# New step orders and a new dealing of the PSUM banks in a four-block kernel that is woven from static step lists

**Trace summary.** The page is one execution under the profiler, slowest core; times in us unless marked ns, Lnnn a source line. Parts: engine busy times, 40 slices in busy tenths (PEclk is TensorE's granted clock), DMA queues, the critical chain, the costliest instruction groups (busy, mean ns, idle before and its releaser), DMA issues.

```text
span 178.7 us, 4402 instructions; the slowest of 8 cores (177.0 to 178.7 us)
## 1 busy us (share of the span) xinstructions
PE 161.2 (90%) x1435; PEld 136.0 (76%) x1435; DVE 134.4 (75%) x512; ACT 118.0 (66%) x454; POOL 70.7 (40%) x146
## 2 busy tenths in 40 slices
PE   4899999999999999999899988798998999684993
PEld 3789999998899988699777867585866888562561
DVE  1357773986798989878788876667997789899851
ACT  4004988876776798734379999639999993412642
POOL 1211397383752335523333222450521344445920
PEclk9999999996999999999999999999999999955555
DMA  3999887000000000000000000000000000000002
GB/s 57 263 289 257 233 236 252 11 0 0 4 2 4 0 2 5 0 4 0 0 0 4 2 0 5 0 0 4 0 2 4 0 5 0 0 0 0 0 4 59
DMA packets 5917, 7.63 MB, mean 43 GB/s; under 512 B 515, under 2 KB 4920, under 8 KB 5768
## 3 DMA queue, kind: packets, MB, share of 16 engines
q1 hardware_dynamic: 5896, 7.36, 14.9%
HBM read 7.09 MB, written 0.26 MB: 41 GB/s over the span
## 4 chain that ended last, share of the span: by engine, by line
PE 62%; DVE 14%; ACT 13%; POOL 3%; issue 3%; DMA 2%; SPq 1%; DVEq 0%; ACTq 0%
PE bank L949 9%; ACT space L866 7%; PE bank L993 5%; PE bank L985 5%; PE bank L1002 4%; PE bank L963 4%; PE bank L1019 4%; PE bank L1008 4%; PE bank L968 3%; PE bank L927 3%; PE bank L933 3%; PE bank L941 3%; PE bank L1151 3%; ACT space L872 3%; DMA x_res<-in_x 2%
## 5 line engine op out<-in xcount | busy, mean ns | idle before, releaser
L651 POOL TENSOR_TENSOR rstd<-veps,half 128x1 f32<-128x1 f32 x24 | 13.2, 548 | 40.2 <-DVE veps L1249 27.1
L702 POOL TENSOR_TENSOR space<-space,frinv 128x256 f32<-128x256 f32 x32 | 19.2, 612 | 17.9 <-DVE frinv L1289 17.6
L812 ACT ACTIVATE space<-bank,fnegmax 128x128 f32<-128x128 f32 x64 | 22.8, 376 | 3.9 <-DVE fnegmax L1284 3.7
L866 ACT ACTIVATE space<-bank,negmax 128x128 f32<-128x128 f32 x64 | 23.1, 404 | 0.0
L837 ACT ACTIVATE mhid<-bank,col 128x128 f32<-128x128 f32 x48 | 14.0, 370 | 8.8 <-PE bank L963 8.7
L949 PE MATMUL bank<-mhT,w_qkv 128*128 128x128 f32 x128 | 17.7, 288 | 0.0
L949 PEld LDWEIGHTS bank<-mhT,w_qkv 128*128 128x128 f32 x128 | 16.4, 203 | 0.3 <-issue 0.2
L866 ACT ACTIVATION_READ_ACCUMULATOR space<-bank,negmax 128x1 f32 x64 | 15.6, 244 | 0.0
L823 ACT ACTIVATE space<-bank 128x256 f32<-128x256 f32 x16 | 5.8, 387 | 14.6 <-PE bank L949 14.5
L963 PE MATMUL bank<-mhT,w_up 128*128 128x128 f32 x96 | 14.8, 286 | 0.5 <-issue 0.5
L818 ACT ACTIVATE space<-bank 128x256 f32<-128x256 f32 x32 | 11.0, 392 | 5.5 <-PE bank L1002 5.5
(11 more groups left out here) (175 smaller groups left out, 433.3 us busy)
## 6 DMA issues: line engine op xcount, KB each, us to landing
w_qkv<-in_w_qkv SPq DMA_DIRECT2D x1, 1152.0 KB, 8.4
w_mod<-in_w_mod SPq DMA_DIRECT2D x1, 896.0 KB, 13.9
w_up<-in_w_up SPq DMA_DIRECT2D x1, 768.0 KB, 9.0
w_down<-in_w_down SPq DMA_DIRECT2D x1, 768.0 KB, 10.9
w_out<-in_L_cond_W_out SPq DMA_DIRECT2D x1, 512.0 KB, 11.8
w_l<-in_w_l SPq DMA_DIRECT2D x2, 256.0 KB, 8.8
w_raw<-in_w SPq DMA_DIRECT2D x1, 512.0 KB, 7.1
adj<-in_mask_BxSxSx_ik SPq DMA_DIRECT2D x1, 440.0 KB
```

What stands on the lines that cost most here:

```text
L651: pool.tensor_tensor(w[g].rstd[:, stat, 0:n], w[g].veps[:, stat, 0:n], half[:, 0:n], ALU.pow).then_inc(rstd_ready.of(g), 1)
L702: pool.tensor_tensor(p, p, wide(w[g].frinv[:, u, :], D), ALU.mult).then_inc(fnormed.of(g), 1)
L812: ins = act.activation(w[g].fprobs[:, u % NP, b, :], P.bank(("S", u))[:, tok(b)], ACT.Exp, bias=w[g].fnegmax[:, u, b:b + 1], accum_out=w[g ...
L866: ins = act.activation(w[g].probs[:, u % NP, i, :], P.bank(("A", u))[:, tok(i)], ACT.Exp, bias=w[g].negmax[:, u, i:i + 1], accum_out=w[g]. ...
```

**Timings so far.**

- time, median of 3 runs: 180.57 us (179.56 to 180.8)
- the profiled execution's own time: 180.82 us
- its span on the slowest core (core 1): 178.7 us; the other cores 177.0 to 178.2 us
- busy on core 1: TensorE, VectorE, ScalarE, GpSimd: 161.2, 134.4, 118.0, 70.7 us
- granted TensorE clock, mean of the span: 0.928 on core 1, 0.942 to 0.952 on the others
- chain that ended last: TensorE 62%, VectorE 14%, ScalarE 13%, GpSimd 3%

**Reference program.**

```python
# L0: DiT block, 16 heads of 64, MLP 512
mod = silu(c) @ W_mod + b_mod                       # 6 vectors of 128: shift, scale, gate, twice
x = x + g_msa * attention(modulate(layernorm(x), sh_msa, sc_msa))      # q,k,v of 1024, W_out 1024x128
x = x + g_mlp * (gelu(modulate(layernorm(x), sh_mlp, sc_mlp) @ W1 + b1) @ W2 + b2)
# L1: rmsnorm, FiLM (2 x 2 vectors of cond @ film_w + b), 1 head of 128, MLP 512
x = x + softmax(Q K^T * D**-0.5) V @ proj_w + proj_b
x = x + gelu(h @ mlp_w1 + mlp_b1) @ mlp_w2 + mlp_b2
# L2: layernorm, 6 vectors of cond @ W_ada + b, 16 heads of 8, MLP 512
x = x + gate1 * (attention(...) @ Wo + bo)
x = x + gate2 * (gelu(...) @ W2 + b2)
# L3: graph attention of every token over the first 20, in two directions, 16 heads of 8
self_feat = concat(x, q) @ W_self.T + b_self
w = softmax(where(cond_adj > 0, q k^T / sqrt(8), NEG) + label_bias)    # 20 keys
output = self_feat + sum over d of (w @ kv) @ Wout[d] + bout[d]
return x + relu(output)
```

**Modification.** All four strings and BANK_OF are replaced. No step is added or taken away, and each step's instructions stay. The core of the diff (TensorE's string in full, of the others and of BANK_OF the first lines):

```diff
@@ -180,39 +180,39 @@
 ORDERS = {
     "PE": (
-        "eAADeBADBBeACADCBDBDAADAsDDADDADAABCDADDABAADeACDCDBDDCABBAABDDCACDDABADCAAsDDABDAeDABADeDADCBCeeDDC"
-        "DADCAADABABCDAMMBMCABJCMJsCMCJBMMJBJMJCBMJBBMCJBMCBMCBJCBCJBBBCJMsJCJMCJCeBCJCJMBCMBJBJCMBCJJMMJCCMJ"
-        "BJCKMJCMJKMLLSKSKSMSMLSKLVSSVLKKVKSLLVKKSSLKVKKLVLKSKLSSLVVKLKLVKVLSKKLKLSLKLSSSVKLVVLKKLLTSTSLTSSTL"
-        "TUUVTUSSTTVbUTVVbUTbUUTTbTUVTbVUVTUTbTVbTUUUTTVUTbVUVTUTfTUbfUUcfcUffUUfcUUbcddcfcdfdddccbcdfcbddcff"
-        "cddfdbcfd"
+        "ACAADBsDABDBACDDeCADDAADABADABDDBDADAADBADCBeBDDAAeDADAACDCADCDADADDADAsAABDDDAAAADCBCDDCCABDsABADAD"
+        "BDBCCDMACACMBMBBCJeCJBBMCeJBJJMJJBCBJMCMCBMCMBsCJJMBBeJCBJJCeBMBMeMJCJCBMCeCBMJBCBMCJBJMCBMCMJJJCMCJ"
+        "BJKCMKJJKSCMMLKLKMSSKKMLVSSLLSKLVVKVLVSKSLKLSVSVSKKLLKSLKSLKLLVKSKLVKVLKSKLLSVVKLVSLSKSLKLKSTLTSTSLT"
+        "TUVUTTUTUVSSbUVTbTUTUUbTTbVVVUTVbbUVUUTbUbTVTUTTVTVUTffUTfUUUTTUfUUUcUfcfbcddfccccddddccbbcfdfdbcdcb"
+        "dfdfdfcdf"
     ),
...
     "DVE": (
-        "AABsBADBDDAADBBCAAADDDADACAADDDCBDDADABADDACBDBACeACADDDBBDCeADAAAACCDAABDeeBDDsACDDADDDBDDCAAADDeCC"
...
+        "AAsCBADBDDCBDACAADDDAADADBAADDBBDAADADAADBDADBCDCCDAeDDBDAADADADABeAAAACDDsDDAADDDBABAeACCADCseABDDA"
...
 BANK_OF = (
-    "3024567130625143765105247635170621745032614276501742530274162507341364560713245761032145204510413072"
...
+    "3021456731460721543076302547310564270165435742105736402576401236246357206345720163052470517402351476"
...
```

More of the change, by code:

```diff
@@ L188 @@
+        "BDBCCDMACACMBMBBCJeCJBBMCeJBJJMJJBCBJMCMCBMCMBsCJJMBBeJCBJJCeBMBMeMJCJCBMCeCBMJBCBMCJBJMCBMCMJJJCMCJ"
+        "BJKCMKJJKSCMMLKLKMSSKKMLVSSLLSKLVVKVLVSKSLKLSVSVSKKLLKSLKSLKLLVKSKLVKVLKSKLLSVVKLVSLSKSLKLKSTLTSTSLT"
+        "TUVUTTUTUVSSbUVTbTUTUUbTTbVVVUTVbbUVUUTbUbTVTUTTVTVUTffUTfUUUTTUfUUUcUfcfbcddfccccddddccbbcfdfdbcdcb"
+        "dfdfdfcdf"
     ),
     "DVE": (
-        "AABsBADBDDAADBBCAAADDDADACAADDDCBDDADABADDACBDBACeACADDDBBDCeADAAAACCDAABDeeBDDsACDDADDDBDDCAAADDeCC"
-        "BAAeDBAAeDMCMAMMBAJCBJBMsBMJeMJJCCCBMJMBJCMBBJMBCCJCBBBJCCCBJCMBBJMCBsMJJCJMeCCJBJBMBJCJCMJMJBCCCMBK"
@@ L192 @@
-        "MJCMJKJJSKCKSLSMLLMMKMSVKSLSVKLVKKSSKSLLVLKLKKVLKLVSKSSSKVLVKVLLKKLKSLVLKSLLSSLKLKKSKLTLSLSSTLTVVVST"
-        "SUTUTVSbUVTTTTbUVVbUTVUTTbbVUUTVVTTUTVbUUTUTUbTVUbTUTVUTUfTfUbfbcUUUUfUcfcfUcdfdccdccdfddcbddcfcfddb"
-        "fcdcbffdd"
+        "AAsCBADBDDCBDACAADDDAADADBAADDBBDAADADAADBDADBCDCCDAeDDBDAADADADABeAAAACDDsDDAADDDBABAeACCADCseABDDA"
+        "BCeDBCBDMCeABMCMAJCCBJCCJMJBMBCJJeeBJBJMCJBMCBBBJMMCCBJCMCBJMsJMBJBMBBCMCJJBCMeMBCJCBJCJMJBJMCCJJCCM"
+        "BKMCKJMJKSKCMLSLSMMMKKLLSVSKLVSSVKKLVVLKSSLKLKKLLKLKVSSSLLSKVVKLLKKSLKVSVKKKVLLLSLLKSSKSTLSLTSLVSVTU"
@@ L195 @@
+        "TTUTUVUTSTSTTVbUVTVbVUUbUVTTbbVbUTVVUbUTUUbTTTUTTVTVTTUfUfUfUbUTUfUfcUUUcfcdfcdcfdbbcdccdcdcddfbdcdf"
+        "cbfddfcfd"
     ),
     "ACT": (
[L197 to L200, removed]
@@ L201 @@
-        "ddbcdfcdf"
+        "AABDDCDADAADCDADCDAABADBAADsBDADADABABDABDBADDCBCADDADeCAeDeDDAABAACADCCADDADeDDAADDAABABDACBAeDCBeB"
+        "AAACJeBJCeJCDCDCBBBDDMMMMBJJMMMMBBCMCBMJJCBJBCJCCJJBBCJJBJCMBMMCJMMCCJBCBBBMCBJBCCJCCJMMCCJBBJJJCCMM"
+        "KJMJSKMMLKMSKKMSVLLVSKKLVLSSKLLKVSSVLLSKLKSLKSKKKLSLLSKVLVKSKSLSLVKKVVVLKSLKKKLSVKLSLLVTSLTsTTTSSLUV"
+        "TUUSUVUSTTbTTTUTbVTUVUTbbbTbUVUTUVTTbVsUUVUVVTUTVUfbUfUTTUUUfTfTUceUcUdcdffddccfbccddcccbfbdfdcsddbd"
+        "fffbdccdf"
     ),
     "POOL": (
-        "AABBAADBAAADCCBCDCCDABDsCCADDADDABAADDssDDADDADDAADeDABAADBBDCeBBeAeDBAACDDABADADeCDDDDCDeDABCDBDADA"
@@ L205 @@
[L205 to L208, removed]
+        "AsAAAABDBDCDDDCDADDADAAADDCABsDAAADCAAAADDDBDCDCDDBDDBACeADBADeAAADDBADABAeDsBBBDABDeADCDDDAAACDDCBD"
+        "BCeeABAMBBAMeCCBBAACJBCCJJJJMCCMCBJMCJJMCeBBMMJJBCBJMJMCMJJBMBCCBBMBJMMCMCMMJJBCCBJCBCBBCJJCJJJJJCMB"
@@ L209 @@
+        "MKKMCKKCSCLLKLLMMKLSSKSSKMMSSLLSLVKVKVSVLSSKKVLKKVKSSKLLSLVVLLLKVLKVVKKKLLSLKSKSSLKKLSTSLTeLSTVVLTTT"
+        "TTSSUUVVSsbUUVUTTUbVUbUUbUTTUVTUbVbTVbVTUVbUTUVTVUTTUUUTffUfTUTTTUcbUcfUfcfcddddcbcfdbfbccdcbcddfddd"
+        "cfcffcdfd"
     ),
@@ L211 @@
 BANK_OF = (
-    "3024567130625143765105247635170621745032614276501742530274162507341364560713245761032145204510413072"
-    "4516320476120354761245706135703625410376520375604125637454170264715230647123056427130564713052736451"
-    "0273640273516273462513467031472640275063457260314257604257602341574156023764753163450734561234506174"
-    "62107354673214053672150367412053741605327416027456102435760241576401526370152463"
+    "3021456731460721543076302547310564270165435742105736402576401236246357206345720163052470517402351476"
+    "0351724607534162371503715037164203574125704610762354701264351672415603721450367251403672540361725430"
+    "1724305160471653271067201647012674506345713046572104572310457263156301472056275036271053405364503627"
+    "36570214750136457023167204567321045672103465723465102374102637542615340726513476"
 )
```

**Outcome.** New time over old: 1.0247, so slower.

The changed kernel takes 184.94 us, median of 6 runs (183.95 to 188.84), against 180.53 us before (6 runs): 4.4 us longer, a ratio of 1.0247 with a 95% interval of 1.0174 to 1.0321. The ratio leaves out two slow executions (188.84 and 184.74 us), in which a core or one half of the chip took longer than the rest at a lower granted clock; the median of the other four is 184.7 us. The profiled execution took 188.84 us, as its slowest core lost the clock once more in mid-kernel, so the comparison goes by its other cores.

What follows compares the result with a forecast made beforehand. TensorE, nearly always busy from 12 to 150 us, was taken as the bound, with order acting through its clock, waits and end: 180.57 - 0.9 (clock) - 0.8 (end) = 178.9 us, range 176.6 to 181.5 us.

Steps and rivals of the forecast that it cites:

- the end: From 155 us, VectorE's L3 softmax sets the pace; last back stream ending five letters earlier was to give 0.8 us back.
- The fall of the clock near 40 us: Half clock behind the modulation matmuls, 40 to 44 us, had an even chance to go: -0.9 us.
- the clock's arithmetic: Cost of the dip at 40 to 44 us with TensorE busy throughout: (1 - 0.575) x 4 = 1.7 us.
- The waits at zero: Rest of the order, TensorE waits of a few tenths each, put at zero with a spread of 1 us.
- The way that the prediction named for the other side: Dip stays, group c's later back stream bunches VectorE's end work, TensorE idles 1.5 us longer: about 182.1 us; slower had 0.17.

Runs made afterwards that it cites:

- joined kernel: One kernel's step order and banks up to a switch, the other's behind: old then new 184.94 us (switch 83 us), 184.8 (120), 184.58 (145); new then old 183.01.

**Why the prediction was wrong.**

The prediction was 178.9 us, a gain of 1.7 us, with 0.17 for slower; the kernel became 4.4 us slower and lies outside the range, which ended at 181.5 us. The step that failed most is the end: the prediction took 0.8 us back there, and the new end costs 3.4 us by itself.

The main cause. The new order of the last 51 of TensorE's 409 steps, nearly all of them L3's, leaves work of the streams that come first for later, and TensorE's clock stays at half for longer. With the old orders up to there and the new ones for these 51 steps alone the kernel took 184.58 us, where the kernel before took 181.19 us in the same runs and 180.5 us over all: 3.4 of the 4.4 us. L3's first three inputs came within 0.05 us of before. But of the 16 transposes of L3's softmax TensorE had done two by 160 us, not four, and GpSimd 2.40 us of work in the ten microseconds from 150 us, not 4.64 (it made that up by 165 us). VectorE's last maximum for that softmax came at 169.05 us in place of 166.92, and the end at 180.3 us in place of 177.0 us on cores that had been in step.

How the 3.3 us divide. In a kernel with the new end and TensorE's gaps filled, two cores of one execution that differed in the clock of the end alone stood 2.1 us apart over that end, and before the change a core whose clock did not come back ended at 178.7 us beside one at 177.0 us: 1.7 us. The last transpose tells the same: it came at 173.82 us before, at 177.60 us with the 51 new steps, and at 175.50 us on the filled core that lost its clock for 3.4 us only; at 155 us that core had been level with the one of the 51 new steps (154.99 and 155.02 us). So around 2 us are an estimate for the clock at half, and the rest, 1.2 to 1.7 us, is the work left for later. It is an estimate, since it compares cores of different kernels.

What is not shown. The other way round, the new orders with the last 51 steps old, was not run, and the bank list was changed along with the strings in every joined kernel, so the two were not parted. The rest of the new orders costs something too: with them up to 83 us and the old ones behind, the kernel took 183.01 us, 2.3 us over before. The two losses do not add up, since the time is that of the slowest core. In the changed kernel itself not every core had the long end: in the profiled execution the clock was at half from 170 to 177 us on the three cores that had also fallen for 6.8 us near 40 us, and they took 181.6 us and more; the other five took 177.1 to 179.8 us. With the 51 new steps alone it was at half there (0.50 to 0.54) on all eight.

The fall of the clock near 40 us. The prediction gave it an even chance to go, worth 0.9 us. That TensorE's 28 records of four columns cause it was right: with 128 columns in each no core fell there, under either order. The chance was taken for the kernel as a whole, and that is the step that failed. It went on three cores, stayed at 3.4 us on two and was 6.8 us on three, where it had been 3.4 us on six and 6.8 us on two, and the slowest core sets the time. With the new orders up to 83 us and the old ones behind, the three cores without it took at most 177.0 us, and the five with 6.8 us took 179.7 us or more. Even its full removal under the old orders gave only 1.1 us (179.58 us, ratio 0.993), not the 1.7 us of the clock's arithmetic. Cores with the same instructions fell and did not fall in one execution, and core 1 of the changed kernel had a mean clock of 0.971 in one execution and of 0.933 in another. The Trainium skill, page TensorE: Matmul & The Clock Gate, section Part 1, says that what decides on the clock "doesn't reset when your kernel starts", so that it depends on how a core's start lies to it. The runs agree as far as they go.

The end. The prediction took 0.8 us back, as the last back stream ends five letters earlier in TensorE's string. This step failed in its sign. A letter's place is not a time: in the kernel with the old orders up to 83 us and the new ones behind, the input of the last stream came at 152.60 us, on before's 152.71, while the ones ahead of it came at 148.93 and 126.34 us where they had come at 144.88 and 122.84. And the inputs were not what mattered most, since the loss stayed when they came as before. What mattered was which of L3's waiting steps each engine did while TensorE still had other work. The prediction also took the clock of the end from core 1 alone, where the last matmuls ran at 0.50; on the other seven cores the clock was back before the end (0.85 to 0.98 from 170 to 177 us), so there was more to lose there than it saw.

The waits at zero. The prediction set the rest of the order at nothing and called TensorE nearly always busy up to 150 us, though on the core that it read TensorE was idle for 5.4 of the 60 us from 80 to 140 us. TensorE was busy for 8.29 us between 90 and 100 us on the changed kernel's core 1, where it had been for 9.32 us, and for 8.37 against 9.17 us between 120 and 130 us. No core's clock fell in these stretches before. Under the new orders one of eight did (95 to 109 us, the core of 186.8 us), and with 128 columns in the modulation matmuls three of eight. That is where the slowest core of the profiled execution (188.84 us) lost time; whether the other executions had such falls was not seen, as only one was profiled.

The way that the prediction named for the other side was nearest: 182.1 us, as the fall near 40 us stays and one group's back stream, which stands five letters later, bunches VectorE's work. Its size was 2.8 us short and its cause not the main one: with that group's input back on time (144.84 us against 144.88) 184.58 us remain.

The clock's way back. Before, the clock was back at 170.3 us on one core, behind a stretch in which TensorE was busy 4.32 of 5 us; the core beside it was busy 4.30 of the same 5 us and did not get it back, so a busy stretch is no warrant here. The Trainium skill, page Perfetto Trace Analysis, section Matmul Optimizations, advises that matmuls "execute back-to-back in batches"; the first of the two cores agrees with that, the second does not.

**What to carry to other kernels.**

In a kernel woven from static orders, look at the last tenth by itself, and ask what finishes a stream (normalize, transpose, sum) and could run under the work of the others: here two of 16 transposes fewer at 160 us went with an end 3.3 us later. Where the clock falls on some cores and not on others, judge an order by the slowest of many cores and executions, not by one trace: 177.1 and 183.2 us stood side by side here. A string's letters are not times; read when each stream's input lands.

**What was not expected.**

Filling 18 identity matmuls into the gaps between 155 and 163 us held the clock at full to 165 us and beyond on every core, and five of eight then lost it at 167 to 169 us for the rest of the span. The gap ahead of the transposes was still open (TensorE idle for 1.85 us up to 166.2 us on one of them); that it made the fall was not tested. The kernel took 184.02 us: here the fill mostly moved the fall.

The same four strings gave spans from 176.6 to 186.8 us, with mean granted clocks of 0.971 to 0.882 over six executions; before the change all spans lay within 176.3 and 180.0 us in 26 of 27 executions beside the experiments (the other took 200.78 us). The quickest cores are as quick as before; what the change brought is the spread above them.
